# Rows of q and k copied from SBUF to SBUF out of dims-first tiles, and the first scores behind the second gate

### What is the reference?

```python
xn = layernorm(x)                        # x: 16 x 256 x 256
qkv = xn @ qkv_w.T + qkv_b               # H = 16 heads of D = 16
q, k = q * emb, k * emb                  # emb = [sin, cos] of position and dim
scores = where(causal, q @ k.T / sqrt(D), -inf)
att = (softmax(scores) @ v) @ out_w.T + out_b
gate, up = xn @ Wg.T, xn @ Wu.T          # Wg, Wu, Wd: 4-bit codes times block scales
ffn = (gelu_tanh(gate) * up) @ Wd.T      # hidden width 2048
out = x + att + ffn
```

### Which lines change?

The q and k columns of the weights are put in an order in which a projected tile holds all 128 (dim, head) pairs dims first, so that row blocks of `qs` and `ks` are 16-partition destinations of one DMA from SBUF. The store to `stack` and the loads from it are replaced by these copies, and the first sequence's q and k are split and copied one after the other. The bias of q and k is brought into the new order through a small DRAM tensor, in pieces of one f32. The position table and the output weights are read in the new order of heads, and v is indexed by the true head. The first two slices of scales come by DMA instead of a selection matmul of TensorE (`spread_scale`, with `pick` and `keep_scale`, all gone), and all scale slices are read directly from SBUF instead of through `ws_scales`. The q weights are loaded ahead of the second half of x; VectorE takes the statistics of that half later, and makes the low parts of its normalised tokens instead of GpSimd. The sixteen hidden tiles have the scores from the second gate on, not the fourth. Two GpSimd operations (low part of the output weights, and adding the output bias to x) move from tiles 13 and 11 to behind the last hidden tile. The keeping of v moves ahead of the second dequantised slice.

```diff
 WARM_MORE = 1
-SCORES0 = 3
+SCORES0 = 1
 SHIFT0 = SCORES0 + NFILLS // 2
 SHIFT1 = SHIFT0 + NFILLS // 2
...
         def head_rows(h, rows):
             y = h // (H // 2)
             return slice(y * SIDE, y * SIDE + rows), h % (H // 2)
+        def true_head(h):
+            return 2 * (h % (H // 2)) + h // (H // 2)
+        def heads_first(w):
+            return w.rearrange("p a (j e) -> p a e j", e=2 * D)
+        def dims_first(w):
+            return w.rearrange("p a (e j) -> p a e j", e=2 * D)
         def slice_cols(s):
...
                     .then_inc(x_in[b], 16)
+            def load_w(third, loaded):
+                cols = slice(third * C, (third + 1) * C)
+                sp.dma_start(wqkv_in[:, :, cols], qkv_wT[:, :, cols]).then_inc(loaded, 16)
             def load_codes(s):
                 if s >= CODE_SLOTS:
                     sp.wait_ge(bits_ready, s - CODE_SLOTS + 1)
...
                     sp.wait_ge(w_high, s - SCALE_SLOTS + 1)
                     sp.wait_ge(w_low, s - SCALE_SLOTS + 1)
-                s0 = ws_scales[0, 0, s, 0, :]
-                src = bass.AP(s0.tensor, s0.offset, [[2 * NW, P // 8], [0, 8], [1, 2 * SW]])
+                rows = P // 16 * SLICES
+                src = sc16[s:rows:SLICES].rearrange("a p n -> a (p n)").unsqueeze(1).broadcast_to([P // 16, 16, 2 * SW])
                 sp.dma_start(scale[:, s % SCALE_SLOTS, :, :].rearrange("p s n -> p (s n)"), src)\
                     .then_inc(scale_in[s % SCALE_SLOTS], 16)
-            def store_stack(b, part):
-                sp.dma_start(stack[b, part].rearrange("p f t -> p (f t)"),
-                             qk16[:, b, part, :, :].rearrange("p f t -> p (f t)")).then_inc(stack_out[b][part], 16)
-            def load_rows(b, part):
-                for y in range(2):
-                    for copy, x in ((0, 1), (1, 0), (2, 0), (2, 1)) if part == 0 else ((0, 0), (1, 1)):
-                        s0 = stack[b, part, 0, 2 * x + y]
-                        src = bass.AP(s0.tensor, s0.offset, [[4 * T, D], [4 * T * D, H // 2], [1, T]])
-                        rows = slice(y * SIDE + copy * D, y * SIDE + (copy + 1) * D)
-                        sp.dma_start((qs, ks)[x][rows, b, :, :], src).then_inc(stack_in[b], 16)
-            def load_stack(b, part):
-                sp.wait_ge(stack_out[b][part], 16)
-                if (b, part) == (0, 0):
-                    sp.wait_ge(ks_filled, 2)
-                load_rows(b, part)
+            def copy_rows(engine, b, part, x, ys=(0, 1)):
+                for y in ys:
+                    for copy in ((1, 2), (0, 2))[x] if part == 0 else (x,):
+                        r0 = y * SIDE + copy * D
+                        engine.dma_start((qs, ks)[x][r0:r0 + D, b, :, :], qk16[:, b, part, 2 * x + y, :])\
+                            .then_inc(rows_in[b], 16)
...
             sp.dma_start(sc[:, :], scales.rearrange("a (s n) -> (a s) n", n=SW)).then_inc(scales_in, 16)
             sp.dma_start(idh[:, :], id_f16).then_inc(idh_in, 16)
+            load_w(0, wqk_loaded[0])
             load_x(1)
-            for third in range(2):
-                cols = slice(third * C, (third + 1) * C)
-                sp.dma_start(wqkv_in[:, :, cols], qkv_wT[:, :, cols]).then_inc(wqk_loaded[third], 16)
+            load_w(1, wqk_loaded[1])
             load_codes(0)
-            sp.dma_start(qb[:, :], qkv_b).then_inc(qb_in, 16)
-            sp.dma_start(emb_sb[:, :], emb).then_inc(emb_in, 16)
-            sp.dma_start(wqkv_in[:, :, 2 * C:3 * C], qkv_wT[:, :, 2 * C:3 * C]).then_inc(wv_loaded, 16)
+            e0 = emb[0]
+            sp.dma_start(emb_sb[:, :], bass.AP(e0.tensor, e0.offset, [[T, D], [0, P // D], [1, T]])).then_inc(emb_in, 16)
+            load_w(2, wv_loaded)
             load_codes(1)
+            sp.wait_ge(bias_out, 16)
+            for f in range(4):
+                b0 = ws_bias[f // 2 * 2, f % 2 * D:f % 2 * D + 1]
+                src = bass.AP(b0.tensor, b0.offset, [[1, D], [2 * D, H // 2]])
+                sp.dma_start(qb[:, f:f + 1], src, allow_slow_non_contiguous=True).then_inc(qb_in, 16)
             sp.wait_ge(scale_split, 4)
-            for twin in range(2):
-                sp.dma_start(ws_scales[:, twin].rearrange("a s p n -> a s (p n)"),
-                             sc16[:, :, :].rearrange("r p n -> r (p n)")).then_inc(scales_out, 16)
+            load_scales(0)
+            load_scales(1)
             load_codes(2)
-            sp.dma_start(vb[:, :], v_b.partition_broadcast(P)).then_inc(const_in, 16)
-            sp.dma_start(mask_sb[:, :], masks[:, P:]).then_inc(const_in, 16)
-            sp.wait_ge(scales_out, 2 * 16)
+            sp.dma_start(vb[:, :], v_b.partition_broadcast(P)).then_inc(vb_in, 16)
+            sp.dma_start(mask_q_sb, masks[:, P:2 * P]).then_inc(mask_q_in, 16)
+            sp.wait_ge(qk_high[0], 1)
+            copy_rows(sp, 0, 0, 0)
+            sp.wait_ge(qk_high[0], 2)
+            sp.wait_ge(ks_filled, 2)
+            copy_rows(sp, 0, 0, 1)
+            sp.wait_ge(q_low, 1)
+            copy_rows(sp, 0, 1, 0)
+            sp.wait_ge(k_low, 1)
+            copy_rows(sp, 0, 1, 1)
             load_scales(2)
             load_codes(3)
             load_scales(3)
-            sp.wait_ge(qk_high, 1)
-            store_stack(0, 0)
-            sp.wait_ge(qk_low[0], 2)
-            store_stack(0, 1)
-            load_stack(0, 0)
-            load_stack(0, 1)
+            sp.dma_start(mask_k_sb, masks[:, 2 * P:]).then_inc(mask_k_in, 16)
+            sp.wait_ge(qk_high[1], 1)
+            copy_rows(sp, 1, 0, 0)
+            copy_rows(sp, 1, 0, 1)
+            sp.wait_ge(qk_low, 1)
+            copy_rows(sp, 1, 1, 0)
+            copy_rows(sp, 1, 1, 1)
             load_codes(4)
             load_scales(4)
             load_codes(5)
-            sp.wait_ge(qk_high, 2)
-            store_stack(1, 0)
-            sp.wait_ge(qk_low[1], 1)
-            store_stack(1, 1)
             load_scales(5)
-            load_stack(1, 0)
-            load_stack(1, 1)
             load_codes(6)
             load_scales(6)
             load_codes(7)
             load_scales(7)
-            sp.dma_start(wo_in[:, :, :], out_wT).then_inc(wo_loaded, 16)
+            for y in range(2):
+                for half in range(2):
+                    w0 = out_wT[y * D, half]
+                    src = bass.AP(w0.tensor, w0.offset, [[2 * D * 2 * C, H // 4], [2 * C, D], [1, C]])
+                    sp.dma_start(wo_in[half * SIDE:(half + 1) * SIDE, y, :], src).then_inc(wo_loaded, 16)
             sp.dma_start(ob[:, :], out_b.partition_broadcast(P)).then_inc(ob_in, 16)
             sp.dma_start(idf[:, :], id_f32).then_inc(idf_in, 16)
             for s in range(8, SLICES):
...
                 nc.gpsimd.tensor_tensor(sc16[:, 1, :], sc_unit[:, :], sc_high[:, :], ALU.subtract).then_inc(scale_split, 1)
-            def low_of_first_k():
-                pool.wait_ge(qk_high, 1)
-                nc.gpsimd.tensor_tensor(qk16[:, 0, 1, 2:4, :], qk[:, 0, 2:4, :], qk16[:, 0, 0, 2:4, :], ALU.subtract)\
-                    .then_inc(qk_low[0], 1)
+            def low_of_first_q():
+                pool.wait_ge(qk_high[0], 1)
+                nc.gpsimd.tensor_tensor(qk16[:, 0, 1, 0:2, :], qk[:, 0, 0:2, :], qk16[:, 0, 0, 0:2, :], ALU.subtract)\
+                    .then_inc(q_low, 1)
             def low_of_second_qk():
-                pool.wait_ge(qk_high, 2)
+                pool.wait_ge(qk_high[1], 1)
                 nc.gpsimd.tensor_tensor(qk16[:, 1, 1, :, :], qk[:, 1, :, :], qk16[:, 1, 0, :, :], ALU.subtract)\
-                    .then_inc(qk_low[1], 1)
+                    .then_inc(qk_low, 1)
             def low_of_inter(n):
                 pool.wait_ge(inter_high, n + 1)
...
             rstd_of_x(0)
-            pool.wait_ge(idh_in, 16)
-            for s in range(SPREAD):
-                rows = P // 16 * SLICES
-                nc.gpsimd.tensor_copy(pick[0:rows, s, :].rearrange("p (a k) -> p a k", k=16),
-                                      idh[0:rows, s:rows:SLICES].unsqueeze(2).broadcast_to([rows, P // 16, 16]))\
-                    .then_inc(pick_ready, 1)
+            low_of_x(1)
             split_scales()
-            low_of_x(1)
             rstd_of_x(1)
-            pool.wait_ge(qb_in, 16)
+            pool.wait_ge(qb_in, 4 * 16)
             nc.gpsimd.tensor_scalar(qbs[:, :], qb[:, :], WSA, None, ALU.mult).then_inc(qb_scaled, 1)
-            low_of_x(2)
-            low_of_x(3)
-            low_of_first_k()
+            low_of_first_q()
             for n in range(NTILES):
                 if n == 0:
                     low_of_second_qk()
                 if n >= 1:
                     low_of_inter(n - 1)
-                if n == 13:
-                    pool.wait_ge(wo_high, 1)
-                    nc.gpsimd.tensor_tensor(wo[:, :, 1, :], wo_in[:, :, :], wo[:, :, 0, :], ALU.subtract).then_inc(wo_low, 1)
-                if n == 11:
```

(125 more changed lines are left out.)

### What does the profiler show before the change?

The page is one execution under the profiler, slowest core; times in us unless marked ns, Lnnn a source line. Parts: engine busy times, 40 slices in busy tenths (PEclk is TensorE's granted clock), DMA queues, the critical chain, the costliest instruction groups (busy, mean ns, idle before and its releaser), DMA issues.

```text
span 118.1 us, 2281 instructions; the slowest of 8 cores (116.0 to 118.1 us)
## 1 busy us (share of the span) xinstructions
PE 108.6 (92%) x858; PEld 62.3 (53%) x858; DVE 92.5 (78%) x182; ACT 51.7 (44%) x93; POOL 41.5 (35%) x40
## 2 busy tenths in 40 slices
PE   6955997999979999999999889997999999999991
PEld 2312886854434443444444344365555566989980
DVE  5319999999999999999999999999799842204041
ACT  5316747322434433333433324588559863331310
POOL 7763712370444545443229618253000000402200
PEclk9995579999999999999999999999999999999999
DMA  2689757524689445999847930000000000000022
GB/s 70 168 251 327 214 99 170 203 71 118 131 106 260 149 121 132 145 196 153 149 96 130 252 110 0 0 6 3 6 0 6 0 0 0 6 0 0 6 85 93
DMA packets 10691, 11.88 MB, mean 101 GB/s; under 512 B 1368, under 2 KB 6936, under 8 KB 10680
## 3 DMA queue, kind: packets, MB, share of 16 engines
q1 hardware_dynamic: 10680, 11.74, 41.4%
HBM read 9.73 MB, written 1.97 MB: 99 GB/s over the span
## 4 chain that ended last, share of the span: by engine, by line
PE 66%; DMA 12%; DVE 9%; SPq 6%; issue 3%; ACT 2%; DVEq 0%
PE bank L795 29%; PE bank L986 17%; DMA xs<-in_x 5%; SPq L289 4%; PE bank L935 4%; PE bank L884 4%; DMA ks<-stack 4%; DMA stack<-qk_space 3%; PE bank L876 3%; DVE bits L605 3%; PE bank L915 3%; PE bank L956 2%; PE bank L940 1%; PE bank L806 1%; DVE W L626 1%
## 5 line engine op out<-in xcount | busy, mean ns | idle before, releaser
L795 PE MATMUL bank<-xT,W 128*128 128x512 f16 x192 | 43.7, 379 | 0.0
L392 POOL TENSOR_TENSOR W<-inter,W 128x512 f16<-128x512 f32 x16 | 21.9, 1367 | 29.5 <-ACT W L468 29.5
L795 PEld LDWEIGHTS bank<-xT,W 128*128 128x128 f16 x192 | 18.7, 98 | 20.7 <-DVE inter L679 0.2
L986 PE MATMUL bank<-W 128*128 128x256 f16 x192 | 24.7, 273 | 0.0
L463 ACT ACTIVATE gel<-bank 128x512 f32<-128x512 f32 x16 | 9.5, 596 | 27.6 <-PE bank L795 27.6
L986 PEld LDWEIGHTS bank<-W 128*128 128x128 f16 x192 | 17.6, 98 | 4.2 <-issue 1.9
L660 DVE TENSOR_REDUCE mx<-bank 128x2 f32<-128x512 f32 (+1 forms) x24 | 15.4, 682 | 0.0
L486 ACT ACTIVATE qk_space<-bank 128x512 f32<-128x512 f32 x24 | 13.1, 595 | 4.5 <-DVE bank L687 4.5
L605 DVE TENSOR_SCALAR bits<-code 128x512 int32<-128x512 int32 x24 | 12.7, 572 | 0.0
L468 ACT ACTIVATE W<-inter 128x512 f16<-128x512 f32 x16 | 10.0, 625 | 6.1 <-DVE inter L679 6.1
L687 DVE TENSOR_TENSOR bank<-bank,mask_sb 128x256 f32<-128x256 f32 (+1 forms) x24 | 11.1, 513 | 1.8 <-PE bank L915 1.7
(11 more groups left out here) (73 smaller groups left out, 106.4 us busy)
## 6 DMA issues: line engine op xcount, KB each, us to landing
code<-in_codes SPq DMA_DIRECT2D x12, 256.0 KB, 7.1
scale<-ws_scales SPq DMA_DIRECT2D x10, 256.0 KB, 6.7
stack<-qk_space SPq DMA_DIRECT2D x4, 256.0 KB, 5.6
w_space<-in_qkv_wT SPq DMA_DIRECT2D x3, 256.0 KB, 7.2
ks<-stack SPq DMA_DIRECT2D x12, 64.0 KB, 2.5
qs<-stack SPq DMA_DIRECT2D x12, 64.0 KB, 2.4
xs<-in_x SPq DMA_DIRECT2D x2, 256.0 KB, 4.7
out<-res SPq DMA_DIRECT2D x4, 128.0 KB, 1.7
```

Source lines behind the costliest of these rows:

```text
L392: nc.gpsimd.tensor_tensor(inter16(n, 1), inter32(n), inter16(n, 0), ALU.subtract).then_inc(inter_low, 1)
L795: last = mm(dst, lhs(a, pl), rhs(a, pr), start=start and n == 0, stop=stop and n == len(terms) - 1, skip_group_check=True)
L986: last = mm(out_sums(s4, tail), inter16(n, pl)[:, s4 // 2, (s4 % 2) * P:(s4 % 2 + 1) * P], W[:, par, pr, cols], start=n == 0 and s4 % 2 == ...
```

### What were the times without the change?

| | |
|---|---|
| time, median of 2 runs | 119.61 us (119.07 to 120.16) |
| profiled execution | 120.2 us |
| span of its slowest core | 118.1 us (all cores 116.0 to 118.1) |
| TensorE matmul busy | 108.6 us, 92% of the span |
| VectorE busy | 92.5 us, 78% |
| ScalarE busy | 51.7 us, 44% |
| GpSimd busy | 41.5 us, 35% |
| DMA | 11.88 MB, mean 101 GB/s |

### Faster or slower?

Run time went up by 25.1%.

The changed kernel took 150.5 us (median of 11 runs, 149.05 to 161.44), the kernel before 120.17 us beside it (median of 10). The ratio is 1.2512, with a 95% interval from 1.2454 to 1.2569: a quarter slower, on all eight cores alike (spans of 143.2 to 148.7 us). Each ratio leaves out slow executions, those in which one die (half of the chip) ran longer at a lower granted clock or which lay over 1.5% above the fastest of their kernel.

What follows compares the result with a forecast made beforehand. The prediction took the kernel as bound at its start by loads of x and the weights, then by TensorE, with VectorE close beside. Sum: 119.6 - 1.2 - 0.6 + 0.3 = 118.1 us, between 115.7 and 121.0.

Steps and rivals of the forecast that it cites:

- the bias comes in pieces of 4 bytes through DRAM in a crowded queue: I charge 0.3 us: At the start: the bias's trip, together with scale slices 2 and 3 issued behind twelve copies, adds 0.3 us.
- The strongest way to the other side: Bias and first two scales arrive late behind the weights, holding the first gate by 3 to 4 us; about 122 us.
- Twelve issues at 0.45 us are 5.4 us: Row copies begun at about 19 us land at about 27 us, when first scores want them; by itself brings nothing.
- The waits of scores for maxima only move forward: In the hidden tiles: the scores' waits for maxima, 0.67 us, come earlier; no time was charged for them.
- The 1.2 us for the new load order and one spread of the scales: At the start: earlier first half of x and q weights, and a 1.06 us spread leaving the projections, save 1.2 us.
- Moving the addition of the output bias: At the slow shifts (63.43 us, 3.65 us a pair): GpSimd's addition moves behind the hidden tiles, saving 0.6 us.

### Why was the prediction wrong?

The forecast was 118.1 us (115.7 to 121.0), a small gain; the kernel took 150.5 us against 120.17 us.

The main cause is the store that brings the q and k bias into its new order: 2 KB written into DRAM as 512 pieces of 4 bytes lying side by side, issued on ScalarE's queue at the start. Without the bias's trip through DRAM the changed kernel took 123.43 us. That store alone, added to the kernel before, took it from 119.3 to 142.77 us. With the store in whole rows and all else as changed, it took 124.78 us.

**The step that failed is "the bias comes in pieces of 4 bytes through DRAM in a crowded queue: I charge 0.3 us"**, a charge that also covered two later slices of scales. The bias's trip cost 27 us. The prediction asked when the bias itself would arrive and took its 2 KB for nothing; it didn't ask what the writes do to the loads beside them. From 4 to 10 us the DMA engines moved 20 GB/s in place of 184, and the q weights landed after 33.0 us instead of about 7.

The Trainium skill, "DMA: Bandwidth & Descriptors", section "Issuing engines are not separate DMA queues", says that DMAs begun on ScalarE and SyncE run on the same 16 engines and interleave; the traces agree, since a store on ScalarE's queue held loads of SyncE's. The same page of the Trainium skill, section "Specifications", says that below 512 bytes the engine does a read-modify-write. By that rule alone each small write is slow wherever it goes; the runs show a finer picture. Added to the kernel before, 512 pieces of 4 bytes written into SBUF left the time at 118.48 us; the store's pieces written 512 bytes apart in DRAM made it 122.17 us, and side by side 142.77 us. So most of it hangs on the pieces lying side by side in DRAM; what in the memory does it stays open.

Section "Queues, rings and completion order" of that page of the Trainium skill adds that a DMA's semaphore write lands only after every earlier write of its DMA engine, across queues; this case's traces fit that. The identity of 32 KB was issued at 1.73 us beside the store of 1.16 us. Its last packet had ended by 10.3 us in the changed kernel, by the trace's packet records, but it was announced only at 35.0 us; with the store alone added to the kernel before, it was 5.1 and 22.6 us. So part of the loss is data that had been moved and was announced late, and part is slow packets, of which the longest of 1 KB lasted 15.9 us (in the kernel before: 1.5 us). Which writes the announcements waited for no run shows.

**The strongest way to the other side was another mechanism.** It was that bias and scales would arrive late behind the weights and hold the first gate by 3 to 4 us (122 us). The first gate was held by 25.0 us, and the other way round: the store of the bias held the weights. With the store in whole rows, so that the trip of the bias and the direct loads of the scales were both kept, the first gate came at 23.00 us, ahead of the 24.03 us of the kernel before.

**"Twelve issues at 0.45 us are 5.4 us" was too small.** Copies out of SBUF took mostly 0.60 us each to issue, 0.56 us at the least. The SyncE timeline of the changed kernel:

```profile
44.81 2.86 SPq L282 DMA_DIRECT2D qs<-qk_space  x4
47.78 2.48 SPq L282 DMA_DIRECT2D ks<-qk_space  x4
50.31 1.24 SPq L282 DMA_DIRECT2D qs<-qk_space  x2
51.59 1.31 SPq L282 DMA_DIRECT2D ks<-qk_space  x2
```

That is 8.1 us for twelve (44.81 to 52.90). The prediction had rows and scores meet at about 27 us, so that the copies cost nothing. In fact the scores, placed two gates earlier, waited 1.57 us for rows in the changed kernel and 2.2 us without the bias's trip. There the scores could start at 27.73 us, near the forecast of 27 us, but by luck: the copies began at 17.92 us and not at 19, and took longer to issue. The first gate, though, stood at 21.47 us and not at 22.8, so TensorE wanted the rows earlier. The scores moved further forward than the rows.

**The twelve copies of the second sequence's rows were left out of the sum.** They stand ahead of code slice 4 in SyncE's list, and VectorE waits for that slice, which TensorE feels as 1.97 us (VectorE timeline of the changed kernel):

```profile
69.51 0.76 DVE L601 TENSOR_SCALAR bits<-code 128x512 int32<-128x512 int32 x2 [2.59 <-DMA code<-in_codes]
```

With the bias's trip out and these copies put behind slices 4 and 5, the kernel took 121.5 us in place of 123.43 us, measured on two chips. On the slowest core that wait (2.11 us) was gone, but a fall of TensorE's clock was not: before, it had followed this wait (1.66 us), now it followed an earlier one (1.69 us). So on that core about half of the 3 to 4 us expected came back.

**"The waits of scores for maxima only move forward" missed.** One grew from 0.67 us to 1.48 us: VectorE had to wait 1.31 us for a slice of scales, issued behind the first twelve copies, before it could take the maxima.

**The 1.2 us for the new load order and one spread of the scales stay open.** Without the bias's trip the first gate came at 21.47 us on the slowest core, against 24.03 us. But in one execution of the kernel before, it came at 21.02 to 24.03 us over the eight cores, so the start varies by more than the gain claimed. Nor is an earlier first gate worth its whole length: on the three cores of the kernel before that had it at 21.02 to 21.33 us, TensorE waited 1.3 us more for VectorE in the tiles that follow, and the hidden tiles took 52.4 to 52.7 us in place of 50.8 to 50.9 us.

**Moving the addition of the output bias: the mechanism is right, the gain is not shown.** The prediction counted 0.6 us for moving GpSimd's addition of the output bias away from VectorE's shifts. The slow shifts follow the addition. In the kernel before, GpSimd's addition runs from 63.13 us for 2.36 us, beside the two shifts that take 3.63 us from 63.43 us; in the changed kernel it runs from 111.89 us, beside the shifts that take 2.44 us from 112.42 us, where such a pair else takes 0.75 us. The Trainium skill, "SBUF — State Buffer", section "Who interferes with whom", describes an exclusive port pair that VectorE and GpSimd share; the traces agree. The wait of 0.97 us that stood behind the slow shifts went, and the part behind the tiles became 0.5 us longer (43.6 to 43.7 us over the eight cores without the bias's trip, 43.1 to 43.2 us before). That would leave about 0.5 us of the 0.6 us counted, but no run moved the addition alone.

### What carries over to other kernels?

Look at every new DMA for the number, the size and the target of its pieces, not for its bytes: 2 KB written into DRAM as 512 neighbouring pieces of 4 bytes cost 23.5 us here, as many pieces of 4 bytes into SBUF nothing measurable. Let the host or the access pattern of a read do a reordering, and keep writes into DRAM in whole rows (2 KB stored in 16 pieces of 128 bytes, with all else of the trip kept, cost about 1.4 us here, by one run). Where one engine issues all DMAs, a direct copy in many parts is paid in issue time by whatever stands behind it in the list, and a step moved earlier is worth only what its inputs allow.

### What did the runs show of the hardware that was not expected?

- 512 writes of 4 bytes side by side in 2 KB of DRAM brought a core's loads from 184 GB/s to 20 to 26 GB/s from 4 to 10 us, and from 182 to 7 to 11 GB/s from 10 to 20 us; 512 bytes apart they cost about 3 us in all (one run). In the changed kernel the store's last packet had ended by 9.3 us, by the packet records (26.8 us with the store alone added to the kernel before), and the DMA engines first moved over 100 GB/s again from 24 to 26 us (141 GB/s).
- A load can be announced long after its packets: the identity's had ended by 5.1 us and it was announced at 22.6 us, with the store alone added to the kernel before.
- A DMA issue can block its engine: SyncE spent 14.41 us in the issue of one code load while the loads were held up, where the same kind of issue else took 0.34 to 0.68 us in that kernel.
- Issuing a copy of 64 KB from SBUF to SBUF took mostly 0.60 us, a load of the same size and the same destination out of DRAM mostly 0.43 to 0.47 us.
- With the second copies moved back, TensorE's granted clock on the slowest core fell from 2.4 to 1.2 GHz after two waits of 1.87 us that ended at 27.47 and 32.87 us, and twelve matmuls took 4.44 us in place of 2.75 us. The length of the waits alone does not tell it: on three other cores of the same execution waits of 2.15 to 2.18 us and of 1.56 to 1.58 us at the same places were followed by no fall. In the kernel before, waits of 0.67 us and 0.97 us were followed by none either.
